# Twelve tiles' choice of experts on one walk of steps, an eviction moved ahead on ScalarE, and two buffers for the second norm's scale

### Which function is being tuned?

```python
x = x + _L0_xattn_ref(_layernorm(x), ctx_1024, ctx_1024, Wq, bq, Wk, bk, Wv, bv, Wo, bo)
x = x + _L0_ffn_ref(_layernorm(x), norm_w, wq, keys, expert_down, expert_up)

def _L0_ffn_ref(x, norm_w, wq, keys, expert_down, expert_up):
    ...
    inv = jax.lax.rsqrt(jnp.mean(x * x, axis=-1, keepdims=True) + EPS)
    x_norm = x * inv * norm_w
    q = (x_norm @ wq).reshape(B, T, HEADS, 2, DIM_KEY)
    sim = jnp.einsum('bthpd,hkpd->pbthk', q, keys)
    s1, i1 = jax.lax.top_k(sim[0], K)          # K = 16 of 64 keys
    s2, i2 = jax.lax.top_k(sim[1], K)
    ...
    all_scores = (s1[..., :, None] + s2[..., None, :]).reshape(B, T, HEADS, K * K)
    final_scores, pk = jax.lax.top_k(all_scores, K)
    final_idx = jnp.take_along_axis(all_idx, pk, axis=-1)
    ...
    hidden = jnp.einsum('btd,bthkd->bthk', x_norm, expert_down[final_idx])
    hidden = jax.nn.gelu(hidden, approximate=False) * jax.nn.relu(final_scores)
    return jnp.einsum('bthk,bthkd->btd', hidden, expert_up[final_idx])
```

### Which lines change?

- One walk of 160 steps takes the place of five, and the 204 tasks of tiles 4 to 15 are spread over its steps 11 to 113 (counted from the walk's first step), in place of 68 tasks over steps 11 to 47 and 136 over steps 48 to 111. So the step in which a tile's numbers are turned and stored changes too: for tiles 7 to 15 it was step 2 and step 10 of a chunk in turn (2, 10, 2, 10, 2, 10, 2, 10, 2), and is 2, 10, 2, 11, 3, 11, 3, 12, 4.
- The input and the similarities of a seventeenth tile, which nothing used, are not made, nor is the padding stored that they read.
- GpSimd's sums for the second half of the heads (`sums`) come in the step of the last search, in place of one step after it; those for the first half stay one step after their search.
- On ScalarE the eviction of a finished chunk (`take_out`) comes first in step 2, in place of behind that step's gelu and coefficient eviction.
- The second norm has two buffers each for statistics and scale, and its scaling stands at step 15 of the third slot and step 2 of the fourth for the two halves, in place of steps 13 and 15 of the third.

```diff
--- before.py
+++ after.py
...
@@ -160,8 +160,9 @@
         half = mem.take(TB)
         half_exp = mem.take(1)
         st6e = mem.take(CH * 6).rearrange("p (t c) -> p t c", t=CH)
-        mve = mem.take(CH * 2).rearrange("p (t c) -> p t c", t=CH)
-        chain = [mem.take(CH) for _ in range(6)]
+        mve = [mem.take(CH * 2).rearrange("p (t c) -> p t c", t=CH) for _ in range(2)]
+        chain = [mem.take(CH) for _ in range(5)]
+        scale2 = [mem.take(CH) for _ in range(2)]
         mem.at = mark
...
@@ -417,53 +415,40 @@
-        def runs(eng, run):
-            run(-1, 3, NA, 4, -1)
-            run(2, 4, NA + 4, TILES - NA - 4, 2)
-            run(6, 1, TILES, 0, 6)
-            run(7, 1, TILES, 0, 7)
-            run(8, 1, TILES, 0, 8)
-
         def on(k, lo, hi):
-            return k is None or lo <= k <= hi
+            return lo <= k <= hi
         FEW = 3
-        def walk(k0, n_slots, t0, n_tiles, kk0):
-
-
-
-            tasks = spread(n_tiles, 0, 16 * n_slots)
-            if kk0 == -1:
-                tasks = [(11 + 5 * n // FEW if n < FEW else 16 + 32 * (n - FEW) // (len(tasks) - FEW), *tasks[n][1:])
-                         for n in range(len(tasks))]
-            turned = t0 - 2 if kk0 in (2, 6) else t0 - 1
-            for x in range(16 * n_slots):
-                sl = x // 16
-                kk = None if kk0 is None else kk0 + sl
-                par = (0 if kk0 is None else kk0) + sl
-                now = {"tasks": [(t0 + t, kind, i) for s, t, kind, i in tasks if s == x],
-                       "fetch": [t0 + (t + 1) for s, t, kind, i in tasks if s == x and (kind, i) == ("search", 4)],
-                       "mult": [(t0 + (t + 1), x - s) for s, t, kind, i in tasks
-                                if x - s in (0, 1) and (kind, i) == ("extract", 0)],
-                       "sums": [(t0 + t, 2 * i // FH) for s, t, kind, i in tasks if s + 1 == x and kind == "search" and
-                                2 * (i + 1) % FH == 0],
-                       "numbers": [t0 + t for s, t, kind, i in tasks if s + 1 == x and (kind, i) == ("choose", 0)],
-                       "turn": [t0 + t for s, t, kind, i in tasks if s + 3 == x and (kind, i) == ("extract", 3)]}
-                if x == 2 and kk0 in (2, 6):
-                    now["turn"].insert(0, t0 - 1)
+        def walk():
+
+            n = (TILES - NA) * len(TASKS)
+            tasks = [(11 + 5 * t // FEW if t < FEW else 16 + 98 * (t - FEW) // (n - FEW),
+                      NA + t // len(TASKS), *TASKS[t % len(TASKS)]) for t in range(n)]
+            turned = NA - 1
+            for x in range(16 * 10):
+                now = {"tasks": [(tile, kind, i) for s, tile, kind, i in tasks if s == x],
+                       "fetch": [tile + 1 for s, tile, kind, i in tasks
+                                 if s == x and (kind, i) == ("search", 4) and tile + 1 < TILES],
+                       "mult": [(tile + 1, x - s) for s, tile, kind, i in tasks
+                                if x - s in (0, 1) and (kind, i) == ("extract", 0) and tile + 1 < TILES],
+                       "sums": [(tile, 2 * i // FH) for s, tile, kind, i in tasks
+                                if kind == "search" and (s + 1, i) in ((x, FH // 2 - 1), (x + 1, FH - 1))],
+                       "numbers": [tile for s, tile, kind, i in tasks if s + 1 == x and (kind, i) == ("choose", 0)],
+                       "turn": [tile for s, tile, kind, i in tasks if s + 3 == x and (kind, i) == ("extract", 3)]}
                 if now["turn"]:
                     turned = now["turn"][-1]
                 now["turned"] = turned
-                yield x % 16, k0 + sl, par % 2, kk, now
+                k = x // 16 - 1
+                yield x % 16, k, k % 2, k, now
         def back(k, par, kk, q, lag):
             q -= lag
             if q >= 0:
                 return k, par, kk, q
-            return k - 1, 1 - par, None if kk is None else kk - 1, q + 16
+            return k - 1, 1 - par, kk - 1, q + 16
         def by_block(numbers):
...
@@ -664,8 +647,8 @@
                 if q == 6:
                     store_choice(LAST)
-            def run(*where):
-                for q, k, par, kk, now in walk(*where):
+            def run():
+                for q, k, par, kk, now in walk():
                     if kk == -1:
                         end(q)
                     if q == 0 and on(kk, 1, 8):
@@ -688,7 +671,7 @@
                     if q == 15 and on(kk, -1, 5):
                         load_choice(k * 2 + 4, 0 if par == 0 else 2)
-            runs(sp, run)
+            run()
             sp.wait_ge(out_wr, 8 * 16)
@@ -784,16 +767,17 @@
             def second_scale(n):
-                a, r, v1, v2, v3, s2 = chain
+                a, r, v1, v2, v3 = chain
+                own, s2 = mve[n % 2], scale2[n % 2]
                 base = 6 * n
                 pool.wait_ge(e_stat, 4 * (n + 1))
-                if n:
-                    pool.wait_ge(e_out, 2 * n)
-                nc.gpsimd.tensor_scalar(a, mve[:, :, 1], EPS, None, ALU.add).then_inc(e_scale, 1)
+                if n >= 2:
+                    pool.wait_ge(e_out, 2 * (n - 1))
+                nc.gpsimd.tensor_scalar(a, own[:, :, 1], EPS, None, ALU.add).then_inc(e_scale, 1)
                 pool.wait_ge(e_scale, base + 1)
                 nc.gpsimd.tensor_tensor(r, a, half[:, 0:CH], ALU.pow).then_inc(e_scale, 1)
                 pool.wait_ge(e_scale, base + 2)
-                nc.gpsimd.tensor_tensor(v1, mve[:, :, 1], r, ALU.mult).then_inc(e_scale, 1)
+                nc.gpsimd.tensor_tensor(v1, own[:, :, 1], r, ALU.mult).then_inc(e_scale, 1)
                 pool.wait_ge(e_scale, base + 3)
                 nc.gpsimd.tensor_tensor(v2, v1, r, ALU.mult).then_inc(e_scale, 1)
                 pool.wait_ge(e_scale, base + 4)
@@ -889,13 +873,13 @@
                     for tile, half in now["sums"]:
                         candidates(tile, half)
                     for tile in now["numbers"]:
+                        steps.restart()
                         expert_numbers(tile)
                     for tile, kind, i in now["tasks"]:
                         if (kind, i) == ("extract", 3):
                             weight_parts(tile)
-                steps.restart()
-
-            runs(pool, run)
+
+            run()
         @block.scalar
@@ -1063,8 +1047,10 @@
                 if q - 1 in SIM_AT:
                     take_sim(NA, SIM_AT.index(q - 1))
-            def run(*where):
-                for q, k, par, kk, now in walk(*where):
+            def run():
+                for q, k, par, kk, now in walk():
+                    if q == 2 and on(kk, 1, 8):
+                        take_out(k)
                     if on(kk, 0, 7):
                         gelu(k * 16 + q, q)
                     k1, p1, kk1, q1 = back(k, par, kk, q, 1)
@@ -1072,14 +1058,12 @@
                         take_coef(k1, p1, q1)
                     if kk == -1:
                         end(q)
-                    if q == 2 and on(kk, 1, 8):
-                        take_out(k)
                     for tile in now["turn"]:
                         take_tok(tile)
                     for tile, n in now["mult"]:
                         take_sim(tile, n)
-            runs(act, run)
+            run()
         @block.vector
@@ -1143,11 +1127,11 @@
                 wait_taken(dve, "o", (b, e))
                 for t in range(CH):
                     nc.vector.bn_stats(st6e[:, t, :], x1[e][:, t, :]).then_inc(e_stat, 1)
-                if n:
-                    dve.wait_ge(e_fin, n)
+                if n >= 2:
+                    dve.wait_ge(e_fin, n - 1)
                 for t in range(CH):
                     dve.wait_ge(e_stat, 4 * n + t + 1)
-                    nc.vector.bn_aggr(mve[:, t, :], st6e[:, t, :]).then_inc(e_stat, 1)
+                    nc.vector.bn_aggr(mve[e][:, t, :], st6e[:, t, :]).then_inc(e_stat, 1)
             def second_norm(b, e):
                 n = 2 * b + e
@@ -1158,7 +1142,7 @@
                 if b:
                     wait_filled(dve, "yT", (b - 1, e))
                 for t in range(CH):
-                    nc.vector.tensor_scalar(y_sb[e][:, t, :], x1[e][:, t, :], mve[:, t, 0:1], chain[5][:, t:t + 1],
+                    nc.vector.tensor_scalar(y_sb[e][:, t, :], x1[e][:, t, :], mve[e][:, t, 0:1], scale2[e][:, t:t + 1],
                                             ALU.subtract, ALU.mult).then_inc(e_out, 1)
             dve.wait_ge(econst, 4)
@@ -1347,8 +1331,8 @@
                         normalise(g - 3)
                     if r == 2 and b >= 1 and i in (12, 14):
                         residual(b - 1, (i - 12) // 2)
-                    if r == 2 and b >= 1 and i in (13, 15):
-                        second_norm(b - 1, (i - 13) // 2)
+                    if b >= 1 and (r, i) in ((2, 15), (3, 2)):
+                        second_norm(b - 1, r - 2)
                     for tile, kind, n in choice.get((g, i), []):
```

(20 more changed lines are left out.)

### What did one profiled run look like?

One profiled execution on the slowest core, in us unless ns is written; L12 is line 12 of the kernel. 1 busy time (PEld: TensorE's weight loads), 2 busy tenths in 40 slices (PEclk: granted clock), 3 DMA queues, 4 the chain that ended last, 5 costly groups with the idle time before them and its releaser, 6 DMA issues.

```text
span 1134.0 us, 27487 instructions
## 1 busy us (share of the span) xinstructions
PE 1025.6 (90%) x10088; PEld 724.9 (64%) x10088; DVE 884.4 (78%) x4242; ACT 395.0 (35%) x741; POOL 628.1 (55%) x790
## 2 busy tenths in 40 slices
PE   5899979987887875799999999999999999999998
PEld 3434344333233235678888788788788788788887
DVE  3776556998998987999988988988989889734110
ACT  2366645544553642222222222222222222222211
POOL 5330520441123127878788778867876887777411
PEclk9699989988897996799999999999999999999999
DMA  7544224222121125200000000000000000010000
GB/s 205 140 131 150 92 78 145 88 89 91 52 68 34 49 103 197 101 6 23 22 22 22 22 22 22 16 23 28 16 23 27 16 23 27 11 32 2 1 19 10
DMA packets 60342, 63.78 MB, mean 56 GB/s; under 512 B 7184, under 2 KB 56592, under 8 KB 59696
## 3 DMA queue, kind: packets, MB, share of 16 engines
q1 hardware_dynamic: 59728, 61.63, 17.1%
q10 hardware_dynamic: 480, 0.39, 0.2%
HBM read 42.34 MB, written 19.66 MB: 55 GB/s over the span
## 4 chain that ended last, share of the span: by engine, by line
PE 68%; DVE 17%; POOL 5%; issue 5%; ACT 2%; DMA 1%; SPq 1%; ACTq 0%; POOLq 0%; DVEq 0%; another core or an unknown queue 0%
PE bank L1434 65%; DVE mem L1340 5%; PE bank L1437 3%; DVE mem L1389 2%; POOL mem L870 1%; DVE mem L1186 1%; DVE mem L1185 1%; POOL mem L731 1%; ACT mem L997 1%; DVE mem L1182 1%; DVE mem L1190 1%; POOL mem L877 1%; DVE mem L1205 1%; DMA parts_d<-mem 1%; DVE mem L1194 1%
## 5 line engine op out<-in xcount | busy, mean ns | idle before, releaser
L1434 PE MATMUL bank<-mem 128*128 128x32 bf16 (+6 forms) x9608 | 979.0, 274 | 67.0 <-DVE mem L1340 13.6
L1434 PEld LDWEIGHTS bank<-mem 128*128 128x128 bf16 (+4 forms) x9608 | 672.4, 123 | 325.5 <-issue 124.1
L870 POOL TENSOR_TENSOR mem<-mem 128x1536 bf16<-128x1536 bf16 x121 | 333.4, 2762 | 93.5 <-DVE mem L1384 53.1
L1340 DVE TENSOR_REDUCE mem<-bank 128x1 f32<-128x512 f32 x256 | 166.1, 682 | 55.6 <-PE bank L1434 55.1
L997 ACT ACTIVATE mem<-bank 128x512 f32<-128x512 f32 x256 | 147.8, 602 | 154.5 <-PE bank L1434 153.6
L1389 DVE TENSOR_TENSOR mem<-mem,bank 128x2048 bf16<-128x2048 bf16 x128 | 155.0, 1212 | 54.7 <-PE bank L1434 54.4
L1052 ACT COPY mem<-bank 128x512 f32<-128x512 f32 x128 | 75.1, 586 | 104.8 <-PE bank L1434 104.8
L877 POOL TENSOR_TENSOR mem<-mem 128x512 f32<-128x512 f32 x64 | 81.4, 1271 | 50.9 <-ACT mem L1041 50.9
L1437 PE MATMUL bank<-mem 128*128 128x128 f32 (+3 forms) x480 | 74.7, 287 | 38.0 <-DVE mem L1118 15.6
L1437 PEld LDWEIGHTS bank<-mem 128*128 128x128 f32 (+3 forms) x480 | 55.5, 141 | 80.1 <-issue 55.3
L1043 ACT ACTIVATE bank<-bank 128x512 f32<-128x512 f32 x64 | 37.2, 582 | 180.5 <-PE bank L1434 180.5
(11 more groups left out here) (109 smaller groups left out, 720.2 us busy)
## 6 DMA issues: line engine op xcount, KB each, us to landing
mem<-parts_d SPq DMA_DIRECT2D x186, 64.0 KB, 2.3
parts_d<-mem SPq DMA_DIRECT2D x16, 384.0 KB, 2.9
mem<-in_L_ffn_expert_down SPq DMA_DIRECT2D x16, 256.0 KB, 2.9
downT_d<-mem SPq DMA_DIRECT2D x16, 256.0 KB, 3.1
mem<-downT_d SPq DMA_DIRECT2D x4, 1024.0 KB, 8.4
mem<-in_L_ffn_expert_up SPq DMA_DIRECT2D x4, 1024.0 KB, 12.0
tok_d<-mem SPq DMA_DIRECT2D x16, 160.0 KB, 1.8
mem<-tok_d SPq DMA_DIRECT2D x16, 160.0 KB, 2.2
```

The source lines that it names most:

```text
L870: nc.gpsimd.tensor_tensor(ow[q % 2], i0, i1, ALU.mult).then_inc(ow_rdy, 1)
L1340: nc.vector.tensor_reduce(nmx[g % 2][:, i % TB, i // TB:i // TB + 1], psum[n % 3][:, :], AX.X, ALU.max, negate=True).then_inc(s_max, 1)
L1434: return nc.tensor.matmul(o, l, r, start=first, stop=last)
```

### How long did it take before?

| | before |
|---|---|
| time, median of 3 runs | 1132.27 us (1129.2 to 1135.19) |
| the profiled execution's own time | 1135.81 us |
| its span | 1134.0 us, granted TensorE clock 0.944 on average |
| TensorE busy, whole span | 1025.6 us (90%) |
| VectorE busy | 884.4 us (78%) |
| GpSimd busy | 628.1 us (55%) |
| ScalarE busy | 395.0 us (35%) |
| 235 to 280 us (attention), TensorE and VectorE busy | 37.69 and 37.97 of 45 us |
| 817 to 903 us (chunks with tasks), TensorE and VectorE busy | 82.57 and 78.97 of 86 us |
| 989 to 1075 us (no tasks any more), TensorE and VectorE busy | 84.84 and 29.25 of 86 us |

### Did it help?

Run time went down by 3.3%.

| | before | after |
|---|---|---|
| median | 1132.49 us | 1096.15 us (1094.54 to 1096.32, 4 runs) |
| ratio | | 0.9671, 95% interval 0.9647 to 0.9694 |
| span of the profiled execution | 1134.0 us | 1094.5 us |
| granted TensorE clock, mean | 0.944 | 0.963 |

The kernel is 36.3 us faster; the spans of the two profiled executions differ by 39.5 us. First the page of after: busy time, and the 40 slices of TensorE and VectorE.

The account below looks back on a forecast made before the run. It took TensorE to bound the chunks, and VectorE and TensorE to hold each other up in attention. The sum was 1132 - 9 - 5 - 7 - 8 + 3 = 1106 us, 1098 to 1118 in 8 of 10 cases.

Parts of the forecast that it names:

- The step that failed: In the chunks, over half the span: TensorE sets the time, so savings from its work or waits count nearly one for one.
- The moved sums: Chunks: earlier GpSimd sums and evenly spread tasks cut TensorE's 10.6 us of waits for weighed hidden values: minus 7 us.
- The second norm: Attention: VectorE's six waits for the scale, 13.7 us, are covered, but partly only uncover waits for TensorE: minus 8 us.
- The eviction: Chunk ends: TensorE's eight waits of 1.16 us for ScalarE go, as it runs under the hidden matmuls: minus 9 us.
- The seventeenth tile: Similarities: eight 128x512 matmuls on TensorE at 592 ns each are left out: minus 4.7 us.
- Against it: Chunks: two tiles turned in step 3, where the output's turn waits for ScalarE's copy, one in step 4: plus 3 us.
- The way to slower: GpSimd's sums wait for the search, delaying weighing; TensorE loses some 4 us in each of 12 tiles: 1154 us; slower 0.04.

### Why was the prediction wrong?

The main cause of the result: before the change, in chunks 2 to 5, VectorE's round set the time: 82 us of work and two stands of 3.1 us a chunk, in which it stood still for small sums of GpSimd, together 89 us. Moving these sums alone, one step forward, took the kernel from 1133.7 to 1117.7 us (15 us by the ratio of the runs) and the period of these chunks, the time from one to the next, from 89.2 us or more to 85.15 us. With VectorE ahead, TensorE is the limit, with 83.8 us of work of its own a chunk, and the earlier eviction then gives 9.3 us more (1108.4 us with both). The second norm gives another 13.6 us, which these don't touch: alone it makes 1119.3 us. I forecast 1106 us, 1098 to 1118; it is 1096.15 us. The direction held, the size didn't.

- **The step that failed: that TensorE sets the time in the chunks, so that what the change takes from its waits shortens the run nearly one for one.** I took it from TensorE's busy share (82.57 of 86 us, VectorE 78.97). In the chunk from 742.5 to 832 us, VectorE's work and stands made 88.8 of 89.5 us, with no wait for TensorE. (In the last of the four chunks the tasks end early, and only behind them, with both stands over, does VectorE wait 12.0 us for TensorE.) Three runs show it. With GpSimd's sums moved alone the periods fell to 85.15 us, although TensorE had the same matmuls. With 1.44 us of additional matmuls in TensorE's wait in each of these chunks, TensorE's clock stayed up and its next matmuls took 1.0 us less, but it then waited 0.75 us more for VectorE in the next chunk, and the time was 1133.1 against 1133.7 us. With the eviction's 1.16 us taken away alone, TensorE's waits for VectorE rose from 10.6 to 16.3 us. The Trainium skill ("Perfetto Trace Analysis", section "Identifying the Most-Contended Engine") takes the engine with the highest occupancy as the most contended one, but has TensorE judged by the busy share of its weight loads or its share of peak arithmetic, not by that of its matmuls. In this chunk the weight loads are busy for 72.34 of 89.5 us (81%) and VectorE for 82.47 us (92%), so by it VectorE comes first, and the trace agrees. With the sums moved alone it is 71.69 and 82.02 of 85.1 us, VectorE still ahead, and there the trace does not agree: it is VectorE that waits for TensorE, 2.3 us.
- **The moved sums, predicted 7 us, gave 15 us alone.** This is the term that was mis-sized most. I priced it by what TensorE waited (10.6 us), not by what VectorE stood (28.9 us, of which 25.1 in the four long chunks, 6.3 us each). When the round is VectorE's, the stands are the price, up to the next limit: 89.2 less 6.3 is 82.9 us, below TensorE's 85.15 (its 83.8 and the eviction's wait), so some 4 us a chunk in four chunks.
- **The second norm, predicted 8 us, gave 13.6 us alone.** In the profiles attention ended 14.8 us earlier, of which up to 2.5 us is the spread between runs. I cut the six waits (13.7 us) because VectorE would only find other waits; its waits for TensorE's scores stayed as they were, 55.1 us before and 54.7 after. TensorE had stood still with VectorE or right behind it at these places (3.56 and 2.00 us behind two of the waits of VectorE), so they counted whole.
- **The eviction, predicted 9 us, gave 4.3 us alone and 9.3 us on top of the moved sums.** The sum held, but only because another part of the change paved the way.
- **The seventeenth tile, predicted 4.7 us, gave about 3.5 by the spans.** The eight matmuls have 592 ns each, but they overlap: their weight loads stand 0.43 us apart, and 8 x 0.43 is 3.4 us. The chunk in which they lay took 80.07 us where the moved sums and the eviction alone had 83.82; 0.28 us of this is one turn of numbers that moved on into the next chunk. The tile was not tried alone.
- **Against it, predicted 3 us, came 4 to 5.** The part that I foresaw is 2 us: in two chunks a tile's numbers are turned (transposed on TensorE) in step 3, just ahead of the output's turn, and TensorE stands 0.89 us for ScalarE's copy; these periods are 84.8 us, not 83.8. Not foreseen, another 2 us: at 605.8 us TensorE stands 1.86 us ahead of a group of similarities, which needs VectorE's keys. These end at 605.70 us and began late because VectorE had waited 1.25 us for GpSimd's expert numbers; that chunk takes 85.92 us. Both steps from one engine's lateness to TensorE's wait are read from the program and the times, not tested.
- **The way to slower didn't come.** GpSimd does stand for the search (81.4 us against 70.2), but no weighing was late for TensorE: GpSimd had 69 us of work in a chunk of 84.

All in all the new walk and the missing seventeenth tile gave nothing net beside the moved sums: the kernel with the moved sums and the eviction but the old walk needs 674.4 us from the end of attention to its end, the changed one 674.9; as the tile is worth some 3.5 us, the walk cost about 4 by this reckoning. With the sums late it does serve: the same stretch takes 694.1 us in the old walk with the eviction first, and 680.9 us in the changed kernel with the sums put back one step later (1101.7 us), as the new walk removes four of nine stands. So moved sums and new walk are two cures of the same stands; their gains are not to be added.

### What carries over to other kernels?

When two engines are within a few per cent of each other, add up each engine's work and its waits for third parties over one period; the engine whose sum is the period sets it, whatever the busy shares say, and a wait on the other one is only its shadow. Here VectorE's sum was 88.8 of 89.5 us. Price the removal of a stand by the engine that stands, down to the next engine's sum. Where two limits lie this close, a part of a change can be worth half alone (the eviction, 4.3 us) of what it is beside another (9.3 us), and two parts can be worth less together than their sum, so try them in pairs.

### What did the runs show of the hardware?

- After TensorE had idled 2.25 us (794.4 to 796.65 us), its granted clock went to 0.81, 0.50 and 0.84 in the three stretches of 2 us from 796 to 802 us, that is down to 1.2 GHz for a part of them, and back; 1.7 us of full clock are lost. The waits of 2.06 to 2.27 us in the other three of these chunks brought it down to 0.50 to 0.52 too. With the same place idle for 1.1 us it stayed at 1.00, and so it did around the waits of 1.16 us for the eviction. The length of one wait alone does not tell: in the kernel with only the eviction put first, waits of 2.47 and 2.24 us (ending at 751.16 and 795.36 us) left the clock at 1.00 throughout their chunk, and one of 2.09 us in the next chunk brought it to 0.90 and then 0.50 in the stretches from 840 to 844 us. The Trainium skill ("TensorE: Matmul & The Clock Gate", section "What's actually happening") says that the clock is either at half or at full rate; the 0.50 and 1.00 here agree, and 0.81 and 0.84 are then means over a stretch with both.
- That loss did not reach the time of the run: in the kernel with additional matmuls in these waits the mean clock of chunks 2 to 5 rose from 0.98 to 1.00, and the time stayed within 0.2%.
